# A graph network's last stage with its outputs kept channels-by-nodes

**Trace summary.** How to read it: one execution, slowest core, us unless ns; L and a number is a source line. 1 busy time by engine, 2 the same in 40 slices (tenths; PEclk the granted TensorE clock), 3 DMA queues, 4 the chain that set the end, 5 groups by cost and what they waited for, 6 DMA issues and landing times. The chain is left out here.

```text
span 4056.7 us, 87619 instructions
## 1 busy us (share of the span) xinstructions
PE 3675.2 (91%) x23420; PEld 2848.1 (70%) x23420; DVE 2899.7 (71%) x7504; ACT 2102.0 (52%) x6864; POOL 2809.9 (69%) x2936
## 2 busy tenths in 40 slices
PE   4999999999999999889999999999999999999974
PEld 3878877877877887776666666666666666666654
DVE  7675575576566567367888888888888888888866
ACT  5454354354345345265555555555555555555532
POOL 6777777777777777617777777777777777777702
PEclk9999999999999999999999999999999999999987
DMA  7555555555455555474555555555555455555423
GB/s 224 156 166 151 147 166 150 146 165 155 143 164 157 148 153 162 129 267 130 133 133 132 133 133 134 133 132 133 133 133 132 132 133 132 134 134 132 129 80 115
DMA packets 491309, 587.92 MB, mean 145 GB/s; under 512 B 247997, under 2 KB 345905, under 8 KB 490306
## 3 DMA queue, kind: packets, MB, share of 16 engines
q0 software_dynamic: 139312, 378.46, 34.5%
q1 hardware_dynamic: 314714, 146.43, 12.8%
q10 hardware_dynamic: 37020, 59.89, 4.1%
HBM read 492.38 MB, written 92.12 MB: 144 GB/s over the span
## 5 line engine op out<-in xcount | busy, mean ns | idle before, releaser
L1136 POOL DMA_INDIRECT work<-up_tab,work x1616 | 1540.0, 953 | 496.3 <-issue 454.6
L1419 ACT ACTIVATE work<-work 128x64 f32<-128x64 f32 x4848 | 1201.3, 334 | 835.7 <-DMA work<-up_tab,work 835.7
L598 POOL DMA_INDIRECT acc<-h_tab,rec_sb x1264 | 1196.8, 947 | 476.4 <-issue 414.0
L1447 PE MATMUL ps<-mlp,work 128*128 128x128 f32 x3232 | 763.5, 318 | 147.0 <-DVE work L1492 137.5
L1447 PEld LDWEIGHTS ps<-mlp,work 128*128 128x128 f32 x3232 | 494.4, 192 | 472.4 <-issue 297.4
L1434 PE MATMUL ps<-m_diag,work 128*128 128x512 f32 x1616 | 809.8, 625 | 9.4 <-DMA work<-r_tab 9.4
L783 PEld LDWEIGHTS ps<-work,acc 128*128 128x128 f32 x5056 | 634.2, 192 | 152.2 <-issue 128.0
L783 PE MATMUL ps<-work,acc 128*128 128x128 f32 x5056 | 650.6, 276 | 13.6 <-DVE work L909 13.6
L1450 PE MATMUL ps<-mlp,work 128*128 128x32 f32 x3232 | 630.3, 277 | 0.0
L1449 PE MATMUL ps<-mlp,work 128*128 128x32 f32 x3232 | 498.2, 236 | 0.0
L1450 PEld LDWEIGHTS ps<-mlp,work 128*128 128x128 f32 x3232 | 494.0, 193 | 0.0
(11 more groups left out here) (235 smaller groups left out, 4272.5 us busy)
## 6 DMA issues: line engine op xcount, KB each, us to landing
r_tab<-acc ACTq DMA_DIRECT2D x202, 256.0 KB
work<-r_tab SPq DMA_DIRECT2D x202, 256.0 KB
work<-up_tab,work POOLq DMA_INDIRECT x1616
acc<-h_tab,rec_sb POOLq DMA_INDIRECT x1264
mlp<-in_edge_attr SPq DMA_DIRECT2D x199, 64.0 KB
h_tab<-work SPq DMA_DIRECT2D x10, 640.0 KB, 7.6
work<-x_tab SPq DMA_DIRECT2D x1, 6400.0 KB, 21.2
x_tab<-mlp ACTq DMA_DIRECT2D x48, 128.0 KB
```

Source lines behind the costliest of these rows:

```text
L598: pool.indirect_dma_start(out=rows_1[:, s, q, :], out_offset=None, in_=h_tab, in_offset=bass.IndirectOffsetOnAxis(ap=rec_i[:, i, q:q + 1], ...
L1136: pool.indirect_dma_start(out=rows_g[:, s, q, :], out_offset=None, in_=table, in_offset=bass.IndirectOffsetOnAxis(ap=idx[:, s, q:q + 1], a ...
L1419: last = nc.scalar.activation(x1s[:, j, v, g, :], rows_g[:, s, q, (v + 1) * C:(v + 2) * C], ACT.Copy, scale=sh[:, s, a:a + 1])
L1447: nc.tensor.matmul(bank[:, 0:4 * W], pair[:, 2, :], hot[:, 1:5, :].rearrange("p a w -> p (a w)"), start=(g == 0), stop=False)
```

**Starting point.**

| what | value |
|---|---|
| median of three runs | 4062.06 us |
| profiled execution: its own time, its span | 4058.82 us, 4056.7 us |
| busy: PE, DVE, ACT, POOL | 91%, 71%, 52%, 69% |
| granted TensorE clock, mean of the span | 0.979 |
| 3850 to 3945 us (end of the edge stage, then the blocks, whose chain begins at 3870.59): PE, DVE, ACT busy, clock | 72.91, 64.65, 34.18 us, 0.89 |
| 3945 to 3996 us (the 25 pairs): PE, DVE, ACT busy, clock | 48.41, 19.12, 23.80 us, 0.91 |
| 3996 to 4057 us (statistics, scaling, stores): PE, DVE, POOL busy, DMA | 1.73, 48.03, 24.72 us, 105 GB/s |

**Reference program.**

```python
h0 = h[:, :C]; h1 = h[:, C:].reshape(n, C, 3)
up0 = h0 @ W_up0; up1 = jnp.einsum('ncx,cd->ndx', h1, W_up1)
x0 = up0[snd]; x1 = up1[snd]                    # gathered for each edge
# m0e, m1e: products of x0, x1 with radial weights and edge_sh
msg0 = jax.ops.segment_sum(m0e, rcv, num_segments=n)
msg1 = jax.ops.segment_sum(m1e, rcv, num_segments=n)
A0 = msg0 @ W_lin0; A1 = jnp.einsum('ncx,cd->ndx', msg1, W_lin1)
sc0 = h0 @ Wsc0; sc1 = jnp.einsum('ncx,cd->ndx', h1, Wsc1)
vv = jnp.sum(A1 * A1, -1)
B0 = Wc0[:, 0] * A0 + Wc0[:, 1] * A0 * A0 + Wc0[:, 2] * vv + Wc0[:, 3] * A0 ** 3 + Wc0[:, 4] * A0 * vv
B1 = (Wc1[:, 0] + Wc1[:, 1] * A0 + Wc1[:, 2] * A0 * A0 + Wc1[:, 3] * vv)[..., None] * A1
o0 = B0 @ WB0 + sc0; o1 = jnp.einsum('ncx,cd->ndx', B1, WB1) + sc1
mu = jnp.mean(o0, 0); xc = o0 - mu; var = jnp.mean(xc * xc, 0)
n0 = xc * jax.lax.rsqrt(var + eps) * gamma0 + beta0
nrm1 = jnp.mean(jnp.sum(o1 * o1, -1) / 3.0, 0)
n1 = o1 * (jax.lax.rsqrt(nrm1 + eps) * gamma1)[None, :, None]
x = x + concatenate([n0, n1.reshape(n, 3 * C)], -1)
```

**Change tried.** The two halves of the nodes, 3200 each, share the partitions: 64 channels of the lower half and 64 of the upper. The node stage now makes its tile pairs from one tile of each half, and writes `h` transposed as four planes of channels by nodes. The edge stage adds its windows into other planes of `acc`, in four additions where it had three, and the `W_lin` step needs eight matmuls a block where it had ten. The last stage works in 16 blocks of 200 columns: `W_lin`, the elementwise chain, `W_sc` and `WB` all in one loop with channels on the partitions, staggered by one block on each engine; ScalarE copies the result into `acc`, and VectorE takes `bn_stats` of it along the free axis. The statistics are then folded over the two halves by a small matmul. ScalarE scales each plane with a scale and a bias per partition, TensorE transposes four planes for each of 25 pairs, and VectorE adds them to `x` out of PSUM. GpSimd has no part in the last stage any more.

```diff
 PAIRS = (2, 4, 4, 4, 4, 4, 2, 1)
-BN = 320
+BN = 200
+HV = N - HN
+NB = HN // BN
+GROUPS = (2, 5, 5, 5, 5, 3)
+assert NB * BN == HN and NB % 2 == 0 and BN <= 256 and 0 < HV - (NB - 1) * BN < BN and sum(GROUPS) == H
...
+        h2p = [flat(t).rearrange("p (n q h c) -> p n q h c", q=4, h=2, c=C) for t in h2p]
+        h2t = [flat(t).rearrange("p (q n) -> p q n", q=4) for t in h2t]
+        ups = [flat(t).rearrange("p (n h d) -> p n h d", h=2, d=D) for t in ups]
+        fold = ones
+        XH = work[:, 0:T * D].rearrange("p (h t d) -> p h t d", h=2, d=D)
...
-                sp.dma_start(h2t_tab[:, t0 * D:(t0 + n) * D], flat(h2t[c % 2][:, 0:n])).then_inc(t_st[0][c % 2], 16)
+                sp.dma_start(h2t_tab[:, :, t0 * P:(t0 + n) * P], h2t[c % 2][:, :, 0:n * P]).then_inc(t_st[0][c % 2], 16)
+                for h in range(2):
+                    sp.dma_start(rows(up_tab, h * H + t0, n), ups[c % 2][:, 0:n, h, :]).then_inc(t_st[1][c % 2], 16)
...
                                 mm = nc.tensor.transpose(ps[:, 2 + pair % 2, m * P:(m + 1) * P],
-                                                         h2p[c % 2][:, 2 * n + m // 2, (m % 2) * P:(m % 2 + 1) * P], ident[:, :])
+                                                         h2p[c % 2][:, n, m].rearrange("p h c -> p (h c)"), ident[:, :])
...
+                            o = ps[:, 4 + pair % 2, :].rearrange("p (h d) -> p h d", h=2)
                             for m in range(4):
-                                mm = nc.tensor.matmul(ps[:, 4 + pair % 2, m * P:(m + 1) * P],
-                                                      h2t[c % 2][:, 2 * n - 2 + m // 2, (m % 2) * P:(m % 2 + 1) * P], up_sb[:, m % 2, :],
-                                                      start=True, stop=True)
+                                mm = nc.tensor.matmul(o[:, :, m * C:(m + 1) * C], h2t[c % 2][:, m, (n - 1) * P:n * P],
+                                                      up_sb[:, min(m, 1), :], start=(m == 0), stop=(m == 3))
...
+                        half = i % 2
+                        xt, ht = XH[:, half, t0 // 2 + i // 2, :], h2p[c % 2][:, i // 2]
                         how = dict(bias=nbias[:, t0 + i:t0 + i + 1], scale=rstd[:, t0 + i:t0 + i + 1])
-                        nc.scalar.activation(ht[:, 0:C], xt[:, 0:C], ACT.Relu, **how).then_inc(t_h, 1)
-                        nc.scalar.activation(ht[:, C:D].rearrange("p (v c) -> p c v", v=3),
+                        nc.scalar.activation(ht[:, 0, half, :], xt[:, 0:C], ACT.Relu, **how).then_inc(t_h, 1)
+                        nc.scalar.activation(ht[:, 1:4, half, :].rearrange("p v c -> p c v"),
                                              xt[:, C:D].rearrange("p (c v) -> p c v", v=3), ACT.Relu, **how).then_inc(t_h, 1)
...
-                        nc.scalar.activation(flat(h2t[c % 2][:, 2 * n:2 * n + 2, :]), ps[:, 2 + pair % 2, :], ACT.Copy).then_inc(t_ht, 1)
+                        nc.scalar.activation(h2t[c % 2][:, :, n * P:(n + 1) * P],
+                                             ps[:, 2 + pair % 2, :].rearrange("p (q x) -> p q x", q=4), ACT.Copy).then_inc(t_ht, 1)
...
-                        below, m0, both = acc[C:P, 0:3, ds(b, W)], acc[0:C, 0, ds(b, W)], acc[:, 0:3:2, ds(b, W)]
+                        below, ends = acc[C:P, 0:3, ds(b, W)], acc[C:P, 0:3:2, ds(b, W)]
+                        two, m0 = acc[0:C, 0:2, ds(b, W)], acc[0:C, 0, ds(b, W)]
                         nc.vector.tensor_tensor(below, below, sums[C:P, 0:3, :], ALU.add).then_inc(add_one, 1)
-                        nc.vector.tensor_tensor(m0, m0, sums[0:C, 3, :], ALU.add).then_inc(add_one, 1)
+                        nc.vector.tensor_tensor(two, two, sums[0:C, 3:6:2, :], ALU.add).then_inc(add_one, 1)
                         dve.wait_ge(add_one, gu * 4 + (2 * j + 2))
-                        nc.vector.tensor_tensor(both, both, sums[:, 4:6, :], ALU.add).then_inc(S3["added"][j], 1)
+                        nc.vector.tensor_tensor(ends, ends, sums[C:P, 4:6, :], ALU.add)
+                        nc.vector.tensor_tensor(m0, m0, sums[0:C, 4, :], ALU.add).then_inc(S3["added"][j], 1)
...
+                def load(b, s):
+                    sp.dma_start(h2s[s], h2t_tab[:, :, ds(b * BN, BN)]).then_inc(u_h2[s], 16)
+
+                for s in range(2):
+                    load(s, s)
                 sp.dma_start(X2, rows(x2_tab, 0, T)).then_inc(u_x2, 16)
+                with sp.Fori(1, NB // 2) as k:
+                    for s in range(2):
+                        sp.wait_ge(u_o[s], k)
+                        load(k * 2 + s, s)
...
+                for g, n in enumerate(GROUPS):
+                    sp.wait_ge(u_fin, first_pair[g + 1])
...
+                        t = h * H + first_pair[g]
+                        m = min(n, T - 2 - t)
...
+                def lin(b, k, s):
+
+                    pe.wait_ge(u_el[s], k * 9)
+                    for q, (plane, wl) in enumerate(((0, 0), (0, 1), (1, 2), (2, 1))):
+                        for h in range(2):
+                            mm = nc.tensor.matmul(A_ps[s][:, q, :], lin_sb[:, wl, h, :], acc[:, plane, ds(b * BN + h * HN, BN)],
+                                                  start=(h == 0), stop=(h == 1))
+                    mm.then_inc(u_lin[s], 1)
+
+                def out_of(b, k, s):
+
+                    pe.wait_ge(u_h2[s], k * 16 + 16)
+                    pe.wait_ge(u_ev[s], k)
...
+                        nc.tensor.matmul(O_ps[s][:, q, :], sc_sb[:, min(q, 1), :], h2s[s][:, q, :], start=(q % 2 == 0), stop=False)
+                    pe.wait_ge(u_el[s], k * 9 + 9)
+                    for q in range(4):
+                        mm = nc.tensor.matmul(O_ps[s][:, q, :], wb_sb[:, min(q, 1), :], acc[:, q, ds(b * BN, BN)],
+                                              start=False, stop=(q % 2 == 1))
+                    mm.then_inc(u_o[s], 1)
...
+                lin(0, 0, 0)
+                with pe.Fori(0, NB // 2 - 1) as k:
+                    lin(k * 2 + 1, k, 1)
+                    out_of(k * 2, k, 0)
+                    lin(k * 2 + 2, k + 1, 0)
+                    out_of(k * 2 + 1, k, 1)
+                lin(NB - 1, NB // 2 - 1, 1)
+                out_of(NB - 2, NB // 2 - 1, 0)
+                out_of(NB - 1, NB // 2 - 1, 1)
...
+                for bank in range(2):
+                    nc.tensor.matmul(ps[:, bank, 0:2], fold[:, :], par[:, 0:2], start=True, stop=True).then_inc(u_sum, 1)
...
+                for g, n in enumerate(GROUPS):
+                    pe.wait_ge(u_sc, 2 * g + 2)
+                    for i in range(first_pair[g], first_pair[g + 1]):
+                        if i >= 8:
+                            pe.wait_ge(u_fin, i - 7)
+                        for q in range(4):
+                            mm = nc.tensor.transpose(ps[:, i % 8, q * P:(q + 1) * P], acc[:, q, i * P:(i + 1) * P], ident[:, :])
+                        mm.then_inc(u_tp, 1)
...
+                def lines(k, s):
+
+                    act.wait_ge(u_lin[s], k + 1)
+                    act.wait_ge(u_el[s], k * 9)
...
+                    nc.scalar.activation(a0[s], A_ps[s][:, 0, :], ACT.Copy).then_inc(u_in[s], 1)
+                    line(hu[s], 3, 1)
+                    line(hp[s], 7, 6)
+                    nc.scalar.activation(sq[s], A_ps[s][:, 1:4, :], ACT.Square).then_inc(u_in[s], 1)
+                    line(hw[s], 4, 2)
+                def keep(b, k, s):
+
+                    act.wait_ge(u_o[s], k + 1)
+                    nc.scalar.activation(acc[:, :, ds(b * BN, BN)], O_ps[s], ACT.Copy).then_inc(u_ev[s], 1)
...
+                def scale_1(g):
+
+                    o = acc[:, 1:4, first_pair[g] * P:first_pair[g + 1] * P]
+                    nc.scalar.activation(o, o, ACT.Identity, scale=s1, bias=0.0).then_inc(u_sc, 1)
...
+                for g in range(1, len(GROUPS)):
+                    scale_1(g)
+                    scale_0(g)
...
+                def moments(b, k, s, last=False):
+
...
+                    else:
+                        nc.vector.bn_stats(row(st0[:, ds(b, 1), :]), acc[:, 0, ds(b * BN, BN)]).then_inc(u_bn[s], 1)
+                    for v in range(3):
+                        nc.vector.bn_stats(row(st1[:, ds(b * 3 + v, 1), :]), acc[:, v + 1, ds(b * BN, BN)]).then_inc(u_bn[s], 1)
...
+                chain(0, 0, 0)
+                with dve.Fori(0, NB // 2 - 1) as k:
+                    chain(k * 2 + 1, k, 1)
+                    moments(k * 2, k, 0)
+                    chain(k * 2 + 2, k + 1, 0)
+                    moments(k * 2 + 1, k, 1)
...
+                for i in range(H):
+                    xt, o = X2H[:, :, i, :], ps[:, i % 8, :].rearrange("p (q h c) -> p q h c", q=4, h=2)
+                    dve.wait_ge(u_tp, i + 1)
+                    nc.vector.tensor_tensor(xt[:, :, 0:C], xt[:, :, 0:C], o[:, 0], ALU.add)
+                    x3 = xt[:, :, C:D].rearrange("p h (c v) -> p v h c", v=3)
```

(189 more changed lines are left out.)

181 lines of the change are left out of this document (30 added, 151 removed).

**After the run.** Change in run time: -1.3%.

The changed kernel takes 4014.55 us, the median of four runs (4014.14 to 4016.02), where the kernel before takes 4063.96 us with its further run counted in: the medians lie 49.4 us apart. The ratio is 0.9873, with a 95% interval of 0.9862 to 0.9885, so the kernel is 1.3% faster. The forecast was 4034 us with a range of 4012 to 4056.

What follows compares the result with a forecast made beforehand. GpSimd's gathers were taken to pace an unchanged edge stage and TensorE, barely, to bind the last stage's loop; 12 us saved in the loop and 16 in the tail, together 28, gave 4034 us, range 4012 to 4056.

Steps and rivals of the forecast that it cites:

- The edge stage keeps its length: Edge stage: GpSimd's gathers (952 ns, four a step) set the pace; the fourth addition's 0.22 us fits VectorE's 0.69 us wait.
- The danger named for the other side: Edge stage: fourth addition not absorbed, TensorE released later in 404 steps, 89 us added, about 4123 us; slower given 0.11.
- Blocks and pairs take 128 us before the change: Last stage of the old kernel: blocks and pairs end one after the other at 3995.7 us, some 128 us after its start.
- TensorE binds the new loop, barely, at 5.9 us a block: Last stage's loop: TensorE about 5.7 us a block, VectorE's chain 3.9 plus 1.5; sixteen blocks at 5.9 are 94 us.
- Filling, draining and a cold start take 17 us: Last stage's loop: filling, draining and a colder clock at the start, put at 17 us on top of 94 us.
- Loads of `h` queued behind the load of `x2` hold up block 2 for 5 us: Last stage's loop: loads of h behind the one big load of x2 may hold up block 2 for 5 us.
- The tail takes 45 us, with the 25 pairs at about 1 us each: End of last stage: statistics 9 us, first scaling and transposes 3, 25 pairs, last stores 8; 45 us, 16 less than 61.
- the loop (116 us put down, 101.7 measured): Last stage's new loop: 94 us of blocks, 17 of filling, draining and cold clock, 5 of load wait; 12 less than before.
- an allowance for VectorE: Last stage's loop: VectorE's chain about 3.9 us at 200 columns, plus an estimated 1.5 us for four bn_stats and hand-overs.

**Why the forecast had the right side and too small a gain.**

The main cause of the 49 us is the last stage: 186.1 us long before and 138.0 after, in the profiled executions. Two parts of it became shorter.

The outputs and their sums take 101.7 us where the blocks and the pairs took 125.1. TensorE now does all three products of a block, one block behind another with no gap once the load of `h` for block 2 is there, while VectorE's chain for the neighbouring block runs beside it. Fewer matmuls are a large part of the 23.4 us: with the two left-out matmuls put back into each block the loop was 10.5 us longer by the traces, the kernel 13.2 us by the medians. Another part is GpSimd. In all three profiled kernels with the old layout its addition of `beta` to `x` stretched one VectorE product from 0.49 to about 7.1 us, and TensorE waited 7.2 to 7.5 us; the new layout puts `beta` into ScalarE's bias. That was read from the traces and not tried alone.

In the tail VectorE is left with statistics and 25 pairs of additions, without scaling, centring, squares or GpSimd at its side: 36.3 us where it took 61.0.

Point by point:

- *The edge stage keeps its length, because GpSimd's gathers set its pace and VectorE's fourth addition fits into its wait.* The length was right: from the first gather to the last it is 2031.0 us before and 2030.2 after, and with the fourth addition alone put into the old kernel the time was 4063.87 us against 4065.25, ratio 0.9999. The addition takes 72 us of VectorE by its records in the traced 1700 us, and makes it busy for 59 us more; about half of that went into the wait for ScalarE (231.7 to 198.7 us), the rest into other idle time. That the gathers set the pace was not tested by itself: TensorE is busy for 1579 of the 1700 us too. The danger named for the other side, an addition that delays every step (4123 us), did not come.
- *Blocks and pairs take 128 us before the change.* A misreading: from the start of their chain they take 125.1 us. It made the forecast gain 3 us too large.
- *TensorE binds the new loop, barely, at 5.9 us a block.* TensorE binds, but clearly: 5.41 us a block without a gap, and two more matmuls in each block cost their full 0.68 us (4027.7 us). The matmul was put at 566 ns for 320 columns, from ten that stood between two waits; back to back it takes 338 ns for 200, where 566 would make 354. VectorE's instructions do sum to some 5.3 us a block by their records. In the trace they overlap, and VectorE is busy 51.0 of 68.0 us, about 4.05 us a block, so no wait for it shows. This term was 8 us too large (16 x 0.49).
- *Filling, draining and a cold start take 17 us.* Mis-sized: with the wait for the load taken away, the loop took 92.1 us, of which 16 x 5.41 are 86.6; 5.5 us are left for all three.
- *Loads of `h` queued behind the load of `x2` hold up block 2 for 5 us.* That the load of `x2` holds them up was right, and the size was off. The load for block 2 landed after 15.3 us where the median is 3.7. TensorE stood for 7.5 us and did the next four matmuls of `W_sc` at a granted clock of 0.50, the lower level (3.04 us in place of 1.35), and with `x2` loaded in pieces between the loads of `h` the loop was 9.6 us shorter (4007.7 us). Whether it was the turn in the queue or the shared bandwidth is not separated. The Trainium skill, page "DMA: Bandwidth & Descriptors", section "Two DMAs through the same engine are not ordered", says that within one queue of one DMA engine descriptors start in order and are pipelined. The trace fits that: the small load was issued behind the large one and waited while the DMA engines were 0.99 busy at 314 GB/s.
- *The tail takes 45 us, with the 25 pairs at about 1 us each.* This step was the other one mis-sized. From the third on the pairs take 0.80 us each, because the two additions of a pair overlap: the wide one is recorded with 718 ns and adds 0.6 to the chain. With a pause behind the second pair all 25 take 21.0 us (25 were put down). Statistics, first scaling and first transposes took 7.6 us (12), and the stores after the last addition 7.7 (8). That VectorE sets the tail was right: with the scaling of the channels given back to it the kernel took 4026.5 us, 12 us more.

So the two terms of the sum that were mis-sized are the loop (116 us put down, 101.7 measured) and the tail (45 against 36.3). The loop's rate was too dear by a matmul taken from between two waits and by an allowance for VectorE, the pairs because each addition was counted at its full recorded length, and the rest is reserve: for filling and draining, and for the statistics. Nearly all of it erred to the same side, and the measured time lies only 2.6 us inside the lower end of the range.

What the forecast took for granted is the stagger, and without it the new layout gains nothing. With the same work done block by block on each engine the kernel took 4085.6 us, 71 us more than with the stagger and some 21 us more than before the change. A block then took 10.24 us. About 3.1 us of that is TensorE's wait for VectorE's chain, and 1.7 more is the clock: behind the wait the `WB` matmuls took 3.03 us in place of 1.35, at a granted clock of 0.51, and over the loop the clock was 0.84 against 0.97. The Trainium skill, page "TensorE: Matmul & The Clock Gate", section "Loop structure matters more than you think", says that the loop nest decides whether matmuls stay at the fast clock, and the two clocks agree.

How the 24.7 us of the tail divide is shown only in part. The scaling moved to ScalarE, which is worth 7.0 us of the tail by the traces (VectorE spends 10.3 us on it when it has it back), and 5 to 7 us were GpSimd working against VectorE (GpSimd taken out of the old tail gave 4059.4 us against 4064.5). The rest, the passes that subtract the mean, square and reduce over nodes, was not tried alone. How the rest of the loop's gain divides between fewer gaps and a higher clock was not isolated.

**What to carry to other kernels.**

When stages alternate between engines, look first for an order in which the engine with the most work never waits, by one block of stagger and a second buffer; a wait on TensorE can cost twice, in its own length and in the clock of the matmuls behind it, as here 3.1 and 1.7 us a block. Estimate a pipelined stage by the busiest engine's own rate, and count an instruction that overlaps its neighbour by what it adds to the chain, not by its recorded length. Look at what an instruction on a helper engine does to the one beside it before counting it as free. A large load that is not needed yet belongs behind, or in pieces between, the small loads that the loop waits for.

**What the hardware showed.**

- With GpSimd at work at the same time, VectorE's addition of 960 elements with two inputs in SBUF took 3.60 us, and 1.44 us without. A product of 320 elements, 0.49 us otherwise, took 7.07 us beside one GpSimd addition of 6.93 us. The Trainium skill, page "GPSIMD Engine Reference", section "8. Key points", says that GpSimd shares its SBUF interfaces with VectorE and contends with VectorE instructions that have two SBUF inputs; the trace agrees, and the tail with six groups on VectorE and four on GpSimd took 61.0 us, with all ten on VectorE 54.3 us.
- A wait of 3.1 us in every block of 10.24 us was enough to bring the matmuls behind it to the lower clock each time (`WB` in 3.03 against 1.35 us, granted clock 0.51), although late in that loop those ahead of the wait ran at the full one (`W_lin` in 2.73 us against 2.71).
